# A causal mask added by matmuls, row maxima by one reduction per bank, and a new order of steps in a latent-attention block

### What is the reference?

```python
scores = jnp.einsum('bld,bvd->blv', hidden_states, visual_hidden_state)
probs = jax.nn.softmax(scores, axis=-1)
return jnp.einsum('blv,bvd->bld', probs, visual_hidden_state)
...
q = jnp.concatenate([q_c, _apply_rope(q_e, cos, sin)], axis=-1)
k = jnp.concatenate([k_c, _apply_rope(k_e, cos, sin)], axis=-1)
scores = jnp.einsum('bhqd,bhkd->bhqk', q, k) * scale
scores = jnp.where(causal[None, None], scores, -jnp.inf)
att = jax.nn.softmax(scores, axis=-1)
y = jnp.einsum('bhqk,bhkd->bhqd', att, v)
return y.transpose(0, 2, 1, 3).reshape(b, t, c) @ Wc
...
gates = _gates(x[:, 0, :], Wr)
mid = jnp.einsum('blh,erh->belr', x, A)
expert_out = jnp.einsum('belr,ehr->belh', mid, Bw)
return x + jnp.einsum('be,belh->blh', gates, expert_out)
...
x = x + _L0_xattn_ref(_layernorm(x, axis=-1), ctx_1024)
x = x + _L0_attn_ref(_layernorm(x, axis=-1), ...)
x = x + _L0_ffn_ref(_layernorm(x, axis=-1), L0_ffn_Wr, L0_ffn_A, L0_ffn_Bw)
```

### What does the change do?

It has four parts. The mask (0 or -1e30) is copied once to 16-bit form, with a 16-bit identity; for each of the four banks a matmul of identity by mask, 512 columns wide, starts the bank, and the 16 score matmuls accumulate on it. VectorE then takes the four negated maxima of a bank with one reduction, without writing the scores back; the sign that the queries carried is dropped. The experts' transfers are issued with both first matrices ahead of both second ones, and each kind has a semaphore of its own. The order of steps of all engines is another.

```diff
 FIRST = {
-    "pe": "DDDDDDDQWSSSSWSSWWSSWWTDWTDWVVWWVTTWVWVVQVVDSDnSSppSpSSSrrSsTTTtVVvVtVTtVvtvQVvVVySoSSSnfSpgppSr"
-          "mSreSsTTVttVTvtV",
+    "pe": "DDDDQDDSSWWWSSSWSSSWWDTDWTWVVWWWDVTTWDVVVQVVSSDnSpprSprSSSSsTTtVtTvVVVtTvtVVvvQVyVSoSSSnfSpgppSr"
+          "mrSeSsTTVttVVvtT",
...
 ROUND = {
-    "pe": "TVtVtvTVVtvTtVVvQvVyVSoSSSnfSpgppSSmrreSsT",
-    "act": "HmHTmHHQHyHHHHHnHHfrrgHvqHukHEETExxTmxEHTmx",
-    "dve": "LLeMNssTsLzshTcLhTcLThhcclLyLRXLoMnfLaLGLgrQMrLMivm",
-    "pool": "+LvLL23rLr1",
-    "sp": "xPPPPPPEPOPPPPPPPPP",
+    "pe": "eSsTTVtVTtvVVvTttVVvQvVyVSoSSSnfSpgppSrmrS",
+    "act": "gHrvHHHqkHuHEETExxTmxHmHETxHmmTHQHyHHHnHHfr",
+    "dve": "aLGLgMrQrivLMmLLeMNsTszLsThsLhcTcLhThcclLyLRXLoMnfL",
+    "pool": "1vLLL23rLr+",
+    "sp": "PPPPPOPxPPPPEPPPPPP",
 }
...
@@ experts (DMA queue)
-                for n in range(2):
-                    e = eng.value_load(topi[0:1, n:n + 1], min_val=0, max_val=E - 1)
+                chosen = [eng.value_load(topi[0:1, n:n + 1], min_val=0, max_val=E - 1) for n in range(2)]
+                for n, e in enumerate(chosen):
                     eng.dma_start(ya[:, :, n * R:(n + 1) * R],
                                   expA[bass.ds(e, 1), :, :].rearrange("o p (c r) -> (o p) c r", r=R)
-                                  ).then_inc(experts_landed, 16)
+                                  ).then_inc(experts_A_landed, 16)
+                for n, e in enumerate(chosen):
                     eng.dma_start(yb[n * R:(n + 1) * R, :],
                                   expB[bass.ds(e, 1), :, :].rearrange("o p n -> (o p) n")
-                                  ).then_inc(experts_landed, 16)
+                                  ).then_inc(experts_B_landed, 16)
@@ self_scores (TensorE)
+                go.wait_ge(mask_ready, 2)
...
+                for j in range(4):
+                    eng.matmul(bank_b[j][:, :].rearrange("p (g t) -> p g t", g=HG), ident_b[:, :],
+                               mask_b[:, :].unsqueeze(1).to_broadcast([P, HG, T]), start=True, stop=False)
                 for g in range(HG):
                     cols = slice(g * T, (g + 1) * T)
                     for j in range(4):
                         rows = slice(j * DH, (j + 1) * DH)
-                        last = eng.matmul(bank_b[j][:, cols], qT[rows, cols], kT[rows, cols], start=True, stop=True)
+                        last = eng.matmul(bank_b[j][:, cols], qT[rows, cols], kT[rows, cols], start=False,
+                                          stop=g == HG - 1)
@@ middle, experts_out (TensorE)
-                go.wait_ge(experts_landed, 64 * (b + 1))
+                go.wait_ge(experts_A_landed, 32 * (b + 1))
...
                 go.wait_ge(mid_scaled, b + 1)
+                go.wait_ge(experts_B_landed, 32 * (b + 1))
@@ query_out, self_exps (ScalarE)
-                eng.activation(qT[:, :], bank_t[:, :], ACT.Copy, scale=-SCALE).then_inc(qT_ready, 1)
+                eng.activation(qT[:, :], bank_t[:, :], ACT.Copy, scale=SCALE).then_inc(qT_ready, 1)
...
-                    last = eng.activation(sc[:, j % 2, cols], bank_b[j][:, cols], ACT.Exp, bias=smax[:, j, g:g + 1],
-                                          scale=-1.0)
+                    last = eng.activation(sc[:, j % 2, cols], bank_b[j][:, cols], ACT.Exp, bias=smax[:, j, g:g + 1])
@@ mask_copies, self_maxima (VectorE)
+            def mask_copies(_):
+                go.wait_ge(ident_landed, 16)
+                eng.tensor_copy(ident_b[:, :], ident[:, :]).then_inc(mask_ready, 1)
+                go.wait_ge(const_landed, 16)
+                eng.tensor_copy(mask_b[:, :], mask).then_inc(mask_ready, 1)
...
-                for g in range(HG):
-                    scores = bank_b[j][:, g * T:(g + 1) * T]
-                    last = eng.tensor_tensor_reduce(scores, scores, mask, 1.0, -MASK, ALU.add, ALU.min,
-                                                    smax[:, j, g:g + 1])
-                last.then_inc(self_max, 1)
+                eng.tensor_reduce(smax[:, j, :], bank_b[j][:, :].rearrange("p (g t) -> p g t", g=HG), AX.X, ALU.max,
+                                  negate=True).then_inc(self_max, 1)
```

More of the change, by code:

```diff
@@ L43 @@
 FIRST = {
-    "pe": "DDDDDDDQWSSSSWSSWWSSWWTDWTDWVVWWVTTWVWVVQVVDSDnSSppSpSSSrrSsTTTtVVvVtVTtVvtvQVvVVySoSSSnfSpgppSr"
-          "mSreSsTTVttVTvtV",
[L46 to L49, removed]
+    "pe": "DDDDQDDSSWWWSSSWSSSWWDTDWTWVVWWWDVTTWDVVVQVVSSDnSpprSprSSSSsTTtVtTvVVVtTvtVVvvQVyVSoSSSnfSpgppSr"
+          "mrSeSsTTVttVVvtT",
+    "act": "HHHQHHWHWHWHHWEWEEHHWTWHTEWHWWHHWHWTWTHHWQHHHnHHHrrvqkHHHuHHEETxxmETEmxHTHxHTm",
+    "dve": "QzLLlLLbWMWLWMLMWLMNWLWTWLWQzLRWWTLWLWTWTLLWlXnLaLLrrMMQLvLMLMNssTsszhLThcLTLLThhcccL",
+    "pool": "1LLL1LL2Lrrv1",
+    "sp": "xPPPPPPxPPPPPPPPPPPPPPPPPPPPPPPPPPPPPPPPxPPPPPPPPPPPPPPxPPPPPPEPPPPOPPPP",
 }
 SKIP = {
[5 rows of a table removed]
[5 rows of a table added]
 }
 ROUND = {
-    "pe": "TVtVtvTVVtvTtVVvQvVyVSoSSSnfSpgppSSmrreSsT",
-    "act": "HmHTmHHQHyHHHHHnHHfrrgHvqHukHEETExxTmxEHTmx",
-    "dve": "LLeMNssTsLzshTcLhTcLThhcclLyLRXLoMnfLaLGLgrQMrLMivm",
-    "pool": "+LvLL23rLr1",
-    "sp": "xPPPPPPEPOPPPPPPPPP",
+    "pe": "eSsTTVtVTtvVVvTttVVvQvVyVSoSSSnfSpgppSrmrS",
[3 more added lines that the diff above has]
+    "sp": "PPPPPOPxPPPPEPPPPPP",
 }
@@ L66 @@
 LAST = {
[L67 to L77, removed]
+    "pe": "eSsTTVtVtTvtVVvtVTVvQvVyVSoSSSnfSSgppprmSSersTTtVVVtTtVvvTVVtvVvQVySSSonSSfpgpSprSSrmeTsTVVVTtVT"
+          "tvtVQvVtvVvVySSoSnSfpgppSSSSmrreTsTTVtVtTVvtvVtvVVvVyVonDpprfpgrsDDttvmvttDvveyDoDDDfgme",
+    "act": "HgrHvHqHkHuHEETxExTmEHTmHxxHmTmHQHyHHHnHfHHHrgrHvHkuqHHEETETxxmHExmTHxHTmmHHQyHHHHHnfHrHrgHvHuqk"
+           "HHEETExTxmEHTxmHxTmHmQHHyHHHnHHfrrHgvHqHHuHkHEETExxTmxHTmmxEHmHTQHHyHHHHHnHfHrgHrvHHqkuEHETxxxmT"
+           "HHEHmTEmTxHmHHQyHHHnHHfHHrgHrvqHHEkEETuETxHxHHmTxmTmQxmHHHHynHHfrHrgHHvHuHHEkqTEHEETxxHmmTxxmHTH"
+           "mynrrqfvkuxxmgmxxmmyfg",
+    "dve": "LGaMLgLrLriMQmLveMNssTsLsThLLhTRchTzcLhcclLLXynLMoafLQGMLLzgirMrLvMNmeLTsTsLsLLhTsThhRlcchccLLyX"
+           "MLnofaGgLLLrrMvLMiMmNeLTsssLLTshhLcchTLhTRccyXnaorfGrvgsssshihcmchhcceyofGgime",
+    "pool": "L1vLL23Lrr+vL1LL23+Lrr1vLLL23rLr1+LvLL23r+rLL1vLL23r+rLLv1LL23r+LrvL1LL231+rLrLvLL23+rLrLvL23r+r"
+            "v3+",
+    "sp": "PPPOPPPPPPPEPPOPEOEO",
 }
-ONCE = {"peW": 12, "actW": 14, "dveW": 14, "spP": STREAM.count("w"), "peD": WARM}
+ONCE = {"peW": 12, "actW": 14, "dveW": 14, "dveb": 1, "spP": STREAM.count("w"), "peD": WARM}
 def in_order(engine, steps):
@@ L169, in perceiver @@
         ident = sb("identity", [P, P])
+        ident_b = sb("identity_16", [P, P], BF16)
+        mask_b = sb("mask_16", [P, T], BF16)
         powm = sb("minus_half", [P, 1])
@@ L195, in perceiver @@
         const_landed, ident_landed, up_landed = sem("constants_landed"), sem("identity_landed"), sem("up_landed")
-        experts_landed, stored = sem("experts_landed"), sem("stored")
+        experts_A_landed, experts_B_landed, stored = sem("experts_A_landed"), sem("experts_B_landed"), sem("stored")
         spent, q_turned, prob_turned = sem("pieces_spent"), sem("q_turned"), sem("prob_turned")
@@ L220, in perceiver @@
         mid_scaled, summed, w_low, powm_set = sem("mid_scaled"), sem("summed"), sem("weights_low"), sem("minus_half_set")
+        mask_ready = sem("mask_ready")
         low_pool, rstd_first, rstd_second = sem("ctx_low_pool"), sem("rstd_first"), sem("rstd_second")
@@ L749, in self_maxima @@
                 go.wait_ge(self_scored, k // 4 + 1)
-                go.wait_ge(const_landed, 16)
                 if k >= 4:
                     go.wait_ge(self_exp, k - 3)
-                for g in range(HG):
-                    scores = bank_b[j][:, g * T:(g + 1) * T]
-                    last = eng.tensor_tensor_reduce(scores, scores, mask, 1.0, -MASK, ALU.add, ALU.min,
-                                                    smax[:, j, g:g + 1])
-                last.then_inc(self_max, 1)
+                eng.tensor_reduce(smax[:, j, :], bank_b[j][:, :].rearrange("p (g t) -> p g t", g=HG), AX.X, ALU.max,
+                                  negate=True).then_inc(self_max, 1)
             def self_low(k):
@@ L815, in gate @@
                 if b:
-                    go.wait_ge(experts_landed, 64 * b)
+                    go.wait_ge(experts_A_landed, 32 * b)
+                    go.wait_ge(experts_B_landed, 32 * b)
                     go.wait_ge(mid_scaled, b)
@@ L843, in vector @@
             eng.memset(powm[:, :], -0.5).then_inc(powm_set, 1)
-            in_order("dve", {"L": low_part, "Q": first_statistics, "z": first_norm, "l": query_low, "M": move_scores,
+            in_order("dve", {"b": mask_copies, "L": low_part, "Q": first_statistics, "z": first_norm, "l": query_low, "M": move_scores,
                              "N": whole_max, "R": whole_sum, "T": prob_low, "X": cross_out, "n": second_norm,
@@ L951 @@
             np.cos(angle), np.sin(angle) * sign,
```

(2 more changed lines are left out.)

### What did one profiled run look like?

One profiled execution on the slowest core, in us unless ns is written; L12 is line 12 of the kernel. 1 busy time (PEld: TensorE's weight loads), 2 busy tenths in 40 slices (PEclk: granted clock), 3 DMA queues, 4 the chain that ended last, 5 costly groups with the idle time before them and its releaser, 6 DMA issues.

```text
span 825.0 us, 13940 instructions
## 1 busy us (share of the span) xinstructions
PE 765.9 (93%) x4760; PEld 627.5 (76%) x4760; DVE 685.6 (83%) x1775; ACT 524.0 (64%) x959; POOL 288.4 (35%) x182
## 2 busy tenths in 40 slices
PE   8999898999999999999989899998999899898975
PEld 7988786878778787877868787886878687686754
DVE  4668988989888888989899898999989897988662
ACT  4665947757584866759385766758585775747240
POOL 1113333353425245442434434343334435132210
PEclk9999999999999999999999999999999999999998
DMA  8996656765667566556657556565656645554011
GB/s 303 312 321 243 203 178 196 224 200 177 191 217 222 187 206 215 188 171 216 192 193 236 197 193 192 191 203 192 229 188 211 218 152 190 175 166 171 1 39 39
DMA packets 63446, 159.67 MB, mean 194 GB/s; under 512 B 22288, under 2 KB 22544, under 8 KB 63376
## 3 DMA queue, kind: packets, MB, share of 16 engines
q1 hardware_dynamic: 62944, 158.36, 57.5%
q10 hardware_dynamic: 432, 0.43, 0.1%
HBM read 154.57 MB, written 4.19 MB: 192 GB/s over the span
## 4 chain that ended last, share of the span: by engine, by line
PE 67%; DVE 18%; ACT 4%; DMA 4%; issue 3%; SPq 2%; POOL 0%; DVEq 0%; ACTq 0%
PE bank_self L304 6%; PE bank_self L306 6%; PE bank_self L305 6%; PE bank_scores L334 6%; PE bank_scores L331 6%; PE bank_scores L332 6%; PE bank_cross_out L357 5%; DVE ctx_low L647 5%; PE bank_cross_out L360 5%; PE bank_cross_out L358 5%; DVE bank_self L755 4%; PE bank_transposed L297 3%; PE bank_self L297 3%; PE bank_scores L297 3%; DMA ctx_raw<-ctxN 2%
## 5 line engine op out<-in xcount | busy, mean ns | idle before, releaser
L502 ACT ACTIVATE ctx_high<-ctx_raw 128x1024 fp32r<-128x1024 f32 x256 | 269.0, 1072 | 101.5 <-PE bank_scores L334 66.9
L866 POOL TENSOR_TENSOR ctx_low<-ctx_raw,ctx_high 128x1024 fp32r<-128x1024 f32 x64 | 172.0, 2688 | 322.8 <-ACT ctx_high L502 322.8
L647 DVE TENSOR_TENSOR ctx_low<-ctx_raw,ctx_high 128x1024 fp32r<-128x1024 f32 x192 | 248.6, 1303 | 13.4 <-ACT ctx_high L502 13.0
L357 PE MATMUL bank_cross_out<-ctx_high,cross_probT_high 128*128 128x512 f32 x256 | 110.4, 431 | 11.6 <-DVE cross_probT_low L689 11.6
L331 PE MATMUL bank_scores<-ctx_high,cross_qT_high 128*128 128x512 f32 x256 | 107.1, 418 | 0.4 <-DVE cross_qT_low L664 0.4
L360 PE MATMUL bank_cross_out<-ctx_low,cross_probT_high 128*128 128x512 f32 x256 | 101.9, 398 | 1.0 <-DVE ctx_low L647 1.0
L358 PE MATMUL bank_cross_out<-ctx_high,cross_probT_low 128*128 128x512 f32 x256 | 100.9, 394 | 0.0
L334 PE MATMUL bank_scores<-ctx_low,cross_qT_high 128*128 128x512 f32 x256 | 100.2, 391 | 0.0
L332 PE MATMUL bank_scores<-ctx_high,cross_qT_low 128*128 128x512 f32 x256 | 99.9, 390 | 0.0
L304 PE MATMUL bank_self<-wqkv_high,tokensT_high 128*128 128x512 f32 x192 | 76.2, 397 | 0.5 <-DVE tokensT_low L725 0.5
L584 ACT ACTIVATE self_scores<-bank_self,self_max 128x128 f32<-128x128 f32 x256 | 73.5, 401 | 3.4 <-DVE self_max L755 3.4
(11 more groups left out here) (129 smaller groups left out, 1513.4 us busy)
## 6 DMA issues: line engine op xcount, KB each, us to landing
ctx_raw<-ctxT SPq DMA_DIRECT2D x128, 512.0 KB, 4.1
ctx_raw<-ctxN SPq DMA_DIRECT2D x128, 512.0 KB, 4.5
ctx_raw<-wdT SPq DMA_DIRECT2D x12, 512.0 KB, 5.6
x_in<-x SPq DMA_DIRECT2D x16, 256.0 KB, 2.7
expert_A<-expA SPq DMA_DIRECT2D x32, 128.0 KB, 2.8
expert_B<-expB SPq DMA_DIRECT2D x32, 128.0 KB, 3.2
out<-x_normed_third SPq DMA_DIRECT2D x16, 256.0 KB, 2.3
ctx_raw<-wc SPq DMA_DIRECT2D x2, 512.0 KB, 5.1
```

The source lines that it names most:

```text
L357: eng.matmul(bank_o[:, :], ph, vh, start=g == 0 and tile == 0, stop=False)
L502: eng.activation(hi[:, n % SPLIT, :], raw[:, slot, :], ACT.Copy).then_inc(ctx_high, 1)
L647: eng.tensor_tensor(lo[:, n % SPLIT, :], raw[:, C_PLACE[n] % RAW, :], f32(hi[:, n % SPLIT, :]), ALU.subtract).then_inc(low_dve, 1)
L866: eng.tensor_tensor(lo[:, n % SPLIT, :], raw[:, C_PLACE[n] % RAW, :], f32(hi[:, n % SPLIT, :]), ALU.subtract).then_inc(low_pool, 1)
```

### How long did it take before?

| | before |
|---|---|
| time, median of 3 (lowest to highest) | 831.65 us (827.7 to 833.45) |
| the profiled execution's own time / its span | 827.07 us / 825.0 us |
| busy: TensorE matmul / weight load | 765.9 us (93%) / 627.5 us (76%) |
| busy: VectorE / ScalarE / GpSimd | 685.6 (83%) / 524.0 (64%) / 288.4 us (35%) |
| chain that ended last | PE 67%, DVE 18%, ACT 4%, DMA 4%, issue 3%, SPq 2% |
| TensorE busy in 60 to 110, 400 to 450, 700 to 750 us | 47.1, 46.0, 46.5 of 50 us |
| TensorE busy in 750 to 790 and in 790 to 825 us | 35.5 of 40 and 22.0 of 35 us |
| granted TensorE clock, mean | 0.989 |
| DMA | 159.67 MB, 194 GB/s |

### What was predicted before the run?

The prediction took TensorE, busy 93% of the span, to bound the kernel. Its terms, +15 - 22 - 1 - 3 = -11 us, gave about 820 us, range 804 to 838.

### Faster or slower?

Faster: a run takes 2.5% less time than it did.

The changed kernel takes 811.6 us (median, 810.83 to 814.07) against 832.55 us for the kernel before, run alongside it: a ratio of 0.9748 with a 95% interval of 0.9714 to 0.9783, so about 21 us less.

A forecast was written before the change was run, and what follows sets the result against it.

The forecast's parts named there:

- the way the prediction had named: TensorE's three largest waits, 27 us, are for steps queued behind VectorE's or ScalarE's other work; its idle time comes back.
- The matmuls' price: On TensorE, 64 added mask matmuls, 512 columns wide, at 0.23 us each cost at most about 15 us.
- The relief's size: VectorE loses about 60 us of 686 us; a bank's maxima are ready about 1.2 us earlier.
- The estimate for the new reductions: On VectorE, one reduction of 512 elements from PSUM takes 0.66 us, so 64 take about 42 us.
- The one for the old: On VectorE, four masked reductions a bank at 327 ns, each with a 144 ns accumulator read: 102.6 us busy in all.
- Relief and order together: With a less loaded VectorE and steps laid out anew, 20 to 25 us of TensorE's idle time come back.
- The tail's term: In the last batch's serial softmax, shorter maxima save 2 us and its mask matmuls cost 0.9 us; summed as -1.
- The experts' term: Waiting for the experts' matrices loses about 1 us in the tail and some 2 us over the rounds; summed as -3.

### Why was the prediction right, and which terms of it were off?

The prediction gave 820 us with a range of 804 to 838 and held faster by over 1% for the likeliest outcome; 811.6 us lies in it, on the side that was forecast. Its sum was plus 15 us for the matmuls, minus 22 for lighter maxima and a new order, minus 1 in the tail, minus 3 for the experts, minus 11 in all; measured are minus 21.

**The main cause.** VectorE's relief is the largest part: the kernel before with one reduction per bank in place of four masked ones, and no mask at all, took 818.6 us against 830.6, 12.0 us less. TensorE's waits for the low halves of the self and of the cross probabilities fell there from 7.2 to 1.3 and from 11.6 to 8.5 us, which is the way the prediction had named. The mask matmuls take back 1 to 2.4 us of it: the changed kernel without them took 810.5 us instead of 811.6, and the kernel with light maxima in the old order took 821.0 us with them and 818.6 without. The experts' loads bring 5.6 us (with them as before the changed kernel took 817.2 us), and the order about 4 us once the maxima are light (821.0 to 817.2), while alone it brings 2.0 us, which is not clear of zero (829.3 us against 831.3, 95% interval of the ratio 0.9933 to 1.0001). The parts add up to minus 12.0, plus 2.4, minus 3.8 and minus 5.6, which is minus 19.0. They are steps of one path, so they must add up; the 2 us to the measured 21 are the difference between two medians of the kernel before, 830.6 and 832.55 us.

**The matmuls' price was the step that failed.** The prediction said that 64 matmuls at 0.23 us would cost at most about 15 us, "all on the engine that bounds the kernel". Their size was right: four of them take 0.95 us in the timeline, 0.24 us each. But the engine, busy 93% of the span, did not bound the kernel in the 4 us where they were put, between a batch's cross scores and its first value matmul. There TensorE has only the self scores to do until the exponentials of the cross attention come back. In the changed kernel without the matmuls it waits 10.3 us for them in all, with the matmuls 0.2 us. In one batch of the changed kernel the stretch from the start of the self scores step to the first value matmul is 4.12 us with them and 3.95 us without them.

**Their price depends on the other half of the change.** The same matmuls added to the kernel before, whose maxima take 1.95 us for two banks, cost 13.8 us (844.4 against 830.6). VectorE works in order, the maxima stand before the low half of the turned probabilities, and they start only after the self scores. While they are heavy this way is the longer one, so TensorE's added time shows in full. With one reduction per bank, 1.21 us for the two, both ways end within 0.05 us of each other in the kernel with the mask change alone (821.0 us), and nearly half of the 0.95 us finds room (the stretch is 4.14 us, without the matmuls 3.63). The new order puts one bank's maxima there instead of two, and 0.78 of the 0.95 us finds room. A sum of terms, each priced alone, cannot give this: 13.8 less 12.0 would be a slower kernel, and the two together gave 10.3 us less (821.0 against 831.3).

**The relief's size was overstated, and half of what is real comes back.** VectorE was to lose about 60 us of 686. The estimate for the new reductions was right, 42 us against 43.0 measured. The one for the old was not: it added two rows, 65.7 and 36.9 us, that overlap in time. In sequence a head's maximum took 0.24 us and not 0.47, so a bank's maxima are ready 0.3 us earlier and not 1.2. With one reduction per bank and no mask, in the old order, VectorE's busy time is 661.2 us instead of 685.6, 24 us less, and the kernel is 12.0 us faster. Relief and order together were put at 20 to 25 us; measured one after the other they are 12.0 and 3.8, about 16. So two misjudged terms stood against each other, the matmuls' by 13 us and this one by 6, and that the sum stayed inside its range is in part luck.

**The tail's term was wrong.** Shorter maxima were to save 2 us and the matmuls to cost 0.9. From the last batch's self-attention step to the turn of its result it was 12.58 us before (788.98 to 801.56) and is 12.69 us now (772.95 to 785.64). Before, the maxima filled 4.1 us of that chain (790.21 to 794.29). Now one bank's maxima take 0.70 us of it and the exponentials of ScalarE follow with 2.17 us in one piece: they had run beside the maxima and came into the chain when those got short. The mask matmuls add 1.0 us in front.

**The experts' term was too small.** It was put at 3 us, 1 in the tail and 2 in the rounds. The changed kernel with the experts' transfers as before took 817.2 us instead of 811.6, so it is 5.6 us. TensorE's waits account for 4.5 of it: 3.2 us in five of the rounds that are gone entirely, and 6.7 us that became 5.4 in the last batch, near the 1 us of the prediction. The remaining 1 us is not accounted for. This is the term's worth in the new order; in the old one it was not measured.

**How the busy share misled.** The Trainium skill, in Perfetto Trace Analysis, section Identifying the Most-Contended Engine, says that the matmul busy share is no good measure of how near a kernel is to its limit, because matmuls are pipelined, and that the share of the peak rate reached and the weight loads' share should be taken. The traces agree on the first point: at a busy share of 96% the 64 mask matmuls cost 1.1 us. The weight loads' share was 76% before and 77% after. Neither share tells in which stretch the room is; the waits do.

### What carries over to other kernels?

Price added work on a busy engine in the stretch where it is put: list what that engine waits for there, and if the work comes before something that another in-order engine must do next, follow that second path too. Two halves of a change that meet in the same stretch have a joint price, so a lighter step on one engine can be what makes added work on another free; measure the four combinations before adding up terms. The run that takes the suspected cost away and the run that adds it to the old kernel can give opposite answers (1.1 us and 13.8 us here), and both are true. And where a hand-written order is laid out anew, look at what runs ahead of the last serial steps: here the new order lost 1.9 us there to a lower TensorE clock.

### What did the hardware show that was not expected?

The granted clock at the end. The kernel keeps TensorE busy in the last batch with filling matmuls whose result nobody reads. The old order has 32 of them directly ahead of the experts' matmuls; the new one has 24 of them earlier, while the last layer norm is computed, and none there. The order strings say so (`fgDDDDme` became `DDDfgme`, D being the filling step), and so does the timeline of TensorE, first of the kernel before:

```profile
812.07 6.30 PE L297 MATMUL bank_cross_out<-identity 128*128 128x128 f32 x32
819.01 1.16 PE L471 MATMUL bank_scores<-ffn_tokensT,expert_A 128*128 128x128 f32 x8 [0.65 <-DMA expert_B<-expB]
820.68 1.13 PE L477 MATMUL bank_scores<-expert_B,midT 128*128 128x512 f32 x2 [0.50 <-DVE midT L835]
```

and of the changed kernel:

```profile
790.54 2.78 PE L301 MATMUL bank_cross_out<-identity 128*128 128x128 f32 x24
...
801.63 2.08 PE L480 MATMUL bank_scores<-ffn_tokensT,expert_A 128*128 128x128 f32 x8 [5.44 <-DMA expert_A<-expA]
804.21 2.07 PE L487 MATMUL bank_scores<-expert_B,midT 128*128 128x512 f32 x2 [0.51 <-DVE midT L847]
```

The busy time in stretches around them, first two of the changed kernel and then one of the kernel before (columns: stretch, length, busy us and instructions of TensorE, weight loads, VectorE, ScalarE, GpSimd, then granted clock, DMA share, GB/s):

```profile
790.00:809.50 19.50, 8.57 (x44) 6.00 (x42) 4.75 (x16) 0.80 (x2) 1.82 (x2) 0.65 0.14 40
800.00:802.00 2.00, 0.37 (x1) 0.37 (x2) 0.00 (x0) 0.00 (x0) 0.00 (x0) 0.50 0.74 183
...
819.00:821.00 2.00, 1.48 (x9) 1.27 (x10) 0.41 (x1) 0.00 (x0) 0.00 (x0) 1.00 0.00 0
```

In the changed kernel TensorE stood idle for 5.44 us ahead of the experts' matmuls, and from 800 us on the granted clock was 0.50, 1.2 instead of 2.4 GHz. In the kernel before it was 1.00 there. The same ten matmuls took 4.15 us instead of 2.29, so 1.9 us of what the change could give was lost to the clock. All eight kernels divide by the order of steps alone: in the four with the new order, whatever the mask and the experts' loads, these matmuls took 4.15 to 4.16 us, and in the four with the old one 2.28 to 2.29 us. So the new order is the cause; that it is so by the filling matmuls fits the rows, but no kernel moved them alone. In the kernel before, the issue of the four transfers and the wait for them took 6.3 us (812.74 to 819.01), in the changed one 4.9 us (796.70 to 801.63), so the clock took back more than the earlier matrices gave in the tail.

A reduction of a whole bank from PSUM, 512 elements to four maxima, takes 683 ns; the addition or subtraction of two operands of that size, one of them in PSUM, takes 682 to 690 ns. The Trainium skill, in VectorE: DVE Perf Modes, section The TRN2 errata, gives 151 cycles on top of one per element at 0.96 GHz for an fp32 addition of two tensors, which is 691 ns for 512 elements; the traces agree within 2%. The four masked reductions of a bank started every 0.25 us in the timeline of the kernel before, though one took 327 ns and its accumulator read 144 ns: 1.0 us a bank in sequence, not the 1.9 us that the two means add up to.
